# A fused cross-attention and mixture-of-experts kernel: one program block instead of two, with a reordered set-up, an interleaved hand-over and split last scatters

## What was changed

Both phases become one block without a barrier between them, and the PSUM banks are declared once and used by both. Set-up: the relative bias is loaded third on the SyncE queue, the value bias arrives already broadcast by a DMA, the query and key weights and biases are laid out on the host so that two large and two small DMAs load them, ScalarE runs one exponential early, and the mirroring moves ahead of the first projection, copied out group by group. Hand-over: the tokens of the first two shared steps are loaded near the end of the attention, the first step's high and low parts are made in its last rounds, and TensorE runs two groups of that step before the last sequence's transposes and the last logits. End: the last step's ScalarE half starts when half of `y_ps` is done, VectorE no longer waits for ScalarE in any expert step, and of the last four scatters two wait for ScalarE's half alone. The computation itself is the same.

```diff
 
             def load_constants():
-                sp.dma_start(bv_row[:, :], bv.rearrange("(a n) -> a n", a=1)).then_inc(bv_ld, 16)
+                sp.dma_start(bias_in[:, :, :], bass.AP(rel.tensor, 0, [[1, P], [RELS, H], [1, S]])).then_inc(rel_ld, 16)
                 sp.dma_start(wv_s[:, :, :], wv.rearrange("(c p) n -> p c n", p=P)).then_inc(const_ld, 16)
+                sp.dma_start(bv_all[:, :], bass.AP(bv.tensor, 0, [[0, P], [1, D]])).then_inc(bv_ld, 16)
                 sp.dma_start(gate_s[:, :, 0:E], gate.rearrange("(c p) n -> p c n", p=P)).then_inc(const_ld, 16)
-                with nc.allow_non_contiguous_dma(reason="a bias vector is spread over the partitions once"):
-                    for dst, src in ((bq_s, bq), (bk_s, bk)):
-                        for g in range(G):
-                            sp.dma_start(dst[32 * g:32 * g + 32, :], src.rearrange("(g m r) -> g r m", g=G, m=DC)[g]
-                                         ).then_inc(const_ld, 16)
-
-            def load_bias():
-                win = bass.AP(rel.tensor, 0, [[1, P], [RELS, H], [1, S]])
-                sp.dma_start(bias_in[:, :, :], win).then_inc(rel_ld, 16)
 
...
                 if isinstance(b, int) and b == -5:
-                    load_constants()
-                if live(b + 4):
+                    load_ctx(0, 0)
+                elif live(b + 4) and not (isinstance(b, int) and b == -4):
                     load_ctx(b + 4, s + 4)
                 if isinstance(b, int) and b == -4:
-                    load_bias()
+                    load_constants()
+                if isinstance(b, int) and b == B - 8:
+                    for n in range(2):
+                        for k in range(4):
+                            sp.wait_ge(x2T_st[k], 16 * (n + 1))
+                        sp.dma_start(sh.inp[n][:, :, :].rearrange("p b (c t) -> p b c t", c=DC), xT_d[:, 4 * n:4 * n + 4]
+                                     ).then_inc(sh.x_ld[n], 16)
...
             store_logits(B - 1)
-            for s in range(2):
-                sp.wait_ge(x1_st[s], 16 * B // 2)
-                sp.wait_ge(x2_st[s], 16 * B // 2)
-            for s in range(4):
-                sp.wait_ge(x2T_st[s], 16 * B // 4)
-            sp.wait_ge(lg_st, 16 * B // 4)
...
-            def broadcast_bias():
-                pool.wait_ge(bv_ld, 16)
-                pool.partition_broadcast(bv_all[:, :], bv_row[0:1, :], channels=P).then_inc(const_pool, 1)
-                pool.wait_ge(const_pool, 2)
-
             def keep_residual(b, s):
+                if isinstance(b, int) and b == 0:
+                    pool.wait_ge(bv_ld, 16)
                 pool.wait_ge(x_ld[s % 4], 16 * rounds(b, s, 4))
                 wait(pool, x1_done, b - 3)
...
-            pe.wait_ge(const_pool, 1)
+            pe.wait_ge(sh.ident_made, 1)
...
@@ -460,15 +442,17 @@
                     weigh_values(b - 1, s - 1)
                 if live(b):
                     probs_T(b, s, 1)
+                if isinstance(b, int) and b == -2:
+                    mirror_bias()
                 if live(b + 2):
                     project_qk(b + 2, s + 2)
                 if live(b - 1):
                     outputs_back(b - 1, s - 1)
-                if s == 2 and live(b - 3):
+                if s == 2 and live(b - 3) and below(b, B):
                     logits(b - 3)
                 if live(b + 1):
                     project_v(b + 1, s + 1)
-                if live(b - 2):
+                if live(b - 2) and below(b, B + 1):
                     rows_T(b - 2, s - 2)
                 if live(b):
                     probs_T(b, s, 3)
@@ -476,14 +460,22 @@
 
             batches(pe, body)
...
+            def scores_read():
+                for g in range(G):
+                    pe.wait_ge(max_done[g], GH * B)
+
+            tail.scores_read = scores_read
+            tail.rows_T = lambda: rows_T(B - 1, 3)
+            tail.logits = lambda: logits(B - 1)
+
         @block.scalar
         def _(act):
-            for m in range(DC):
-                for dst, src in ((wq_s, wq), (wk_s, wk)):
-                    for c in range(DC):
-                        act.dma_start(dst[:, c, m * P:(m + 1) * P].rearrange("p (g r) -> p g r", g=G),
-                                      src[c * P:(c + 1) * P].rearrange("p (g m r) -> p m g r", g=G, m=DC)[:, m]
-                                      ).then_inc(const_ld, 16)
+            for dst, src in ((wq_s, wq), (wk_s, wk)):
+                act.dma_start(dst[:, :, :], src.rearrange("(c p) n -> p c n", p=P)).then_inc(const_ld, 16)
+            act.dma_start(bq_s[:, :], bq).then_inc(const_ld, 16)
+            act.dma_start(bk_s[:, :], bk).then_inc(const_ld, 16)
+            act.wait_ge(par0, 4)
+            act.activation(warm[:, :], ppow[:, :], ACT.Exp)
...
+                if isinstance(b, int) and b == B - 1:
+                    first_tokens_hi()
+
+            def first_tokens_hi():
+                act.wait_ge(sh.x_ld[0], 16)
+                act.activation(sh.xhi[0][:, :, :].rearrange("p c (b t) -> p c b t", t=S),
+                               sh.inp[0][:, :, :].rearrange("p b (c t) -> p c b t", c=DC), ACT.Copy
+                               ).then_inc(sh.xhi_done, 1)
...
             def keep_bias():
-                dve.wait_ge(flipped, 1)
                 for g in range(G):
+                    dve.wait_ge(flipped, g + 1)
                     last = dve.tensor_copy(nbias[:, g, :, :], s_ps[g][:, :, :])
                 last.then_inc(nbias_done, 1)
...
-                if isinstance(b, int) and b == -1:
-                    keep_bias()
                 if live(b + 1):
                     add_bias_and_max(b + 1, s + 1, 0)
                     add_bias_and_max(b + 1, s + 1, 1)
@@ -660,11 +658,14 @@
                     probs_out(b, s, 1)
                 if live(b + 1):
                     add_bias_and_max(b + 1, s + 1, 2)
+                if isinstance(b, int) and b == -3:
+                    constants()
+                if isinstance(b, int) and b == -2:
+                    keep_bias()
+                    queries_and_keys(0, 0)
                 if live(b + 3):
                     norm_in(b + 3, s + 3)
-                if isinstance(b, int) and b == -2:
-                    constants()
-                if live(b + 2):
+                if live(b + 2) and at_least(b, -1):
                     queries_and_keys(b + 2, s + 2)
...
+                if isinstance(b, int) and b == B - 1:
+                    first_tokens_lo()
+
+            def first_tokens_lo():
+                dve.wait_ge(sh.xhi_done, 1)
+                dve.tensor_tensor(sh.xlo[0][:, :, :].rearrange("p c (b t) -> p c b t", t=S),
+                                  sh.inp[0][:, :, :].rearrange("p b (c t) -> p c b t", c=DC),
+                                  sh.xhi[0][:, :, :].bitcast(fp32).rearrange("p c (b t) -> p c b t", t=S),
+                                  ALU.subtract).then_inc(sh.xlo_done, 1)
 
...
-            load_tokens(0, 0)
+                sp.wait_ge(sh.lo_done, 3 * e + k + 1)
+                sp.dma_start(sh.raw[k][:, :].rearrange("p (c n) -> p c n", c=DC if k < 2 else FC),
+                             w_src[k][e].rearrange("(c p) n -> p c n", p=P)).then_inc(sh.loaded[k], 16)
+
+            for s in range(2):
+                sp.wait_ge(sh.x1_st[s], 16 * B // 2)
+                sp.wait_ge(sh.x2_st[s], 16 * B // 2)
+            for s in range(4):
+                sp.wait_ge(sh.x2T_st[s], 16 * B // 4)
+            sp.wait_ge(sh.lg_st, 16 * B // 4)
             sp.dma_start(logit[:, :, :], lg_d.rearrange("i (j e) t -> (i j) e t", e=LW)[:, 0:E, :]).then_inc(lg_ld, 16)
-            load_tokens(1, 1)
             load_residual(0, 0)
             for k in range(3):
...
-            pool.memset(ident[:, :], 0.0).then_inc(ident0, 1)
+            pool.wait_ge(step, 1)
             pool.iota(first_row[:, :], pattern=[[0, 1]], base=0, channel_multiplier=S).then_inc(rows_made, 1)
-            pool.wait_ge(ident0, 1)
-            pool.affine_select(out=ident[:, :], in_=ident[:, :], compare_op=ALU.not_equal, fill=1.0,
-                               base=0, pattern=[[-1, P]], channel_multiplier=1).then_inc(ident_made, 1)
...
                 pool.wait_ge(ya_done, ready)
-                pool.wait_ge(yb_done, ready)
+                if not (isinstance(n, int) and n == SH + E * Q - 1):
+                    pool.wait_ge(yb_done, ready)
 
                 if q == 0:
                     for s in range(2):
                         wait(pool, y_st[s], before)
                 for r in range(R):
+                    if r == R // 2 and isinstance(n, int) and n == SH + E * Q - 1:
+                        pool.wait_ge(yb_done, ready)
                     pool.indirect_dma_start(
...
-            pe.wait_ge(ident_made, 1)
...
+                    if r == R // 2 - 1 and isinstance(n, int) and n == SH + E * Q - 1:
+                        last.then_inc(yh_done, 1)
```

(140 more changed lines are left out.)

36 lines of the change are left out of this document (11 added, 25 removed).

## The computation

```python
x = x + xattn(layernorm(x), ctx_1024)        # 16 heads of 16, bias rel_emb[:, i - j + 124], softmax
h = layernorm(x)
scores = softmax(h @ gate_w.T).transpose(0, 2, 1)
topk_w, topk_idx = top_k(scores, 16)         # 16 tokens for each of 16 experts, in each sequence
x_tok = take_along_axis(h, topk_idx)
eo = (gelu(x_tok @ Wg[e].T) * (x_tok @ Wu[e].T)) @ Wd[e].T * topk_w
out = x + zeros.at[topk_idx].add(eo) + (gelu(h @ Ws_g.T) * (h @ Ws_u.T)) @ Ws_d.T
```

## Baseline

| what | value |
| --- | --- |
| median of 3 runs | 2810.51 us |
| lowest and highest | 2808.17 and 2813.86 us |
| profiled execution, own time | 2817.05 us |
| its span in the profile | 2815.3 us |
| TensorE matmul busy | 2714.2 us (96%) |
| VectorE busy | 1882.9 us (67%) |
| ScalarE busy | 1537.5 us (55%) |
| GpSimd busy | 1236.7 us (44%) |
| mean granted TensorE clock | 0.992 of full speed |

### Its profile

One profiled execution on the slowest core, in us unless ns is written; L12 is line 12 of the kernel. 1 busy time (PEld: TensorE's weight loads), 2 busy tenths in 40 slices (PEclk: granted clock), 3 DMA queues, 4 the chain that ended last, 5 costly groups with the idle time before them and its releaser, 6 DMA issues.

```text
span 2815.3 us, 68314 instructions
## 1 busy us (share of the span) xinstructions
PE 2714.2 (96%) x22048; PEld 2315.1 (82%) x22048; DVE 1882.9 (67%) x6924; ACT 1537.5 (55%) x3845; POOL 1236.7 (44%) x1440
## 2 busy tenths in 40 slices
PE   7999999999999999899999999999999999999997
PEld 6777777777777777688888888888888888888886
DVE  6999999999999998566444445555555555555552
ACT  4788888888888888343333333333333333333332
POOL 2444444444444444000000016666666666666663
PEclk9999999999999999899999999999999999999998
DMA  3222222222222222422322224444444444444432
GB/s 97 76 79 76 82 79 78 79 80 79 76 81 79 78 78 67 140 90 94 105 93 89 89 83 106 84 84 84 84 83 85 83 84 83 83 83 84 83 65 34
DMA packets 226673, 234.95 MB, mean 83 GB/s; under 512 B 26481, under 2 KB 205426, under 8 KB 226418
## 3 DMA queue, kind: packets, MB, share of 16 engines
q1 hardware_dynamic: 173170, 165.49, 18.4%
q0 software_dynamic: 49152, 67.14, 14.5%
q10 hardware_dynamic: 4224, 0.52, 0.1%
HBM read 130.31 MB, written 102.76 MB: 83 GB/s over the span
## 4 chain that ended last, share of the span: by engine, by line
PE 59%; POOL 0%; issue 0%; DMA 0%; DVE 0%; ACT 0%; DVEq 0%; ACTq 0%; POOLq 0%
PE y_ps L944 19%; PE g_ps L927 19%; PE u_ps L927 19%; PE x_ps L912 2%; POOL out L870 0%; DMA inp<-normed_rows_transposed 0%; DVE xlo L1135 0%; ACT xhi L980 0%; DVE hlo L1156 0%; DVE h L1149 0%; ACT hhi L1009 0%; ACT g L1003 0%; DVE yo L1170 0%; ACT yo L996 0%; DVEq L696 0%
## 5 line engine op out<-in xcount | busy, mean ns | idle before, releaser
L518 ACT ACTIVATE pr<-sc,nmax 128x128 f32<-128x128 f32 x2048 | 651.2, 396 | 0.0
L870 POOL DMA_INDIRECT out<-yo,idx x256 | 416.5, 1627 | 305.3 <-DVE yo L1170 221.6
L854 POOL DMA_INDIRECT inp<-normed_rows,idx x256 | 284.4, 1111 | 445.6 <-DVE xlo L1135 331.6
L1003 ACT ACTIVATE g<-g_ps 128x512 f32<-128x512 f32 x384 | 229.0, 596 | 452.2 <-PE u_ps L927 452.1
L598 DVE CUSTOM_DVE_ANT_0 sc<-s_ps,nbias 128x128 f32<-128x128 f32 x2048 | 460.6, 285 | 21.7 <-issue 12.2
L1156 DVE TENSOR_TENSOR hlo<-h,hhi 128x512 fp32r<-128x512 f32 x384 | 266.8, 695 | 272.5 <-ACT hhi L1009 272.5
L1009 ACT ACTIVATE hhi<-h 128x512 fp32r<-128x512 f32 x384 | 242.7, 632 | 364.1 <-DVE h L1149 364.1
L944 PE MATMUL y_ps<-whi,hhi 128*128 128x256 f32 x1536 | 427.8, 279 | 2.8 <-DVE hlo L1156 2.8
L944 PE MATMUL y_ps<-whi,hlo 128*128 128x256 f32 x1536 | 427.6, 278 | 0.0
L944 PE MATMUL y_ps<-wlo,hhi 128*128 128x256 f32 x1536 | 427.5, 278 | 0.0
L1149 DVE TENSOR_TENSOR h<-u_ps,g 128x512 f32<-128x512 f32 x384 | 264.6, 689 | 215.3 <-ACT g L1003 214.9
(11 more groups left out here) (105 smaller groups left out, 4828.1 us busy)
## 6 DMA issues: line engine op xcount, KB each, us to landing
xt<-in_x SPq DMA_DIRECT2D x128, 128.0 KB, 2.0
ct<-in_ctx SPq DMA_DIRECT2D x128, 128.0 KB, 2.1
x_rows<-x SPq DMA_DIRECT2D x128, 128.0 KB, 1.7
normed_rows<-x SPq DMA_DIRECT2D x128, 128.0 KB, 1.7
normed_rows_transposed<-x2T SPq DMA_DIRECT2D x128, 128.0 KB, 1.7
inp<-normed_rows_transposed SPq DMA_DIRECT2D x32, 512.0 KB, 5.3
res<-x_rows SPq DMA_DIRECT2D x32, 512.0 KB, 4.7
out<-yo SPq DMA_DIRECT2D x32, 512.0 KB, 3.3
```

The source lines that it names most:

```text
L518: act.activation(pr[s % 2][:, g, j, :], sc[s % 2][:, g, j, :], ACT.Exp, bias=nmax[s % 2][:, g, j:j + 1], scale=-1.0).then_inc(exp_done[g], 1)
L854: pool.indirect_dma_start(out=inp[q % 2][:, r, :], out_offset=None, in_=xn_rows, in_offset=bass.IndirectOffsetOnAxis(ap=idx_e[es][:, q * R ...
L870: pool.indirect_dma_start(out=out_rows, in_=yo[q % 2][:, r, :], in_offset=None, out_offset=bass.IndirectOffsetOnAxis(ap=idx_e[es][:, q * R ...
L1003: act.activation(act_g[f % 2][:, :], g_ps[f % 2][:, :], ACT.Gelu).then_inc(gelu_done, 1)
```

## Measured

Change in run time: -0.41%.

| | before | after |
| --- | --- | --- |
| median | 2813.78 us | 2801.15 us |
| lowest to highest | 2808.17 to 2815.59 us | 2799.27 to 2802.47 us |
| span of the profiled execution | 2815.3 us | 2799.4 us |
| mean granted TensorE clock | 0.992 | 0.996 |

The changed kernel is faster: its time over that of the kernel before is 0.9959, with a 95% interval of 0.9946 to 0.9972, some 8 to 15 us. Forecast were 18 us and a time between 2784 and 2801; the time lies just above that range.

The account below looks back on a forecast made before the run. The prediction took TensorE, busy 96% of the span, to bound the long stages, and summed start 5, hand-over 9 and end 4 to 18 us saved, giving 2792 us, 8 in 10 between 2784 and 2801.

Parts of the forecast that it names:

- three places: Start, hand-over and end, where TensorE stands idle; the change was to act on these, for 18 us in all.
- Start: Before the first scores: broadcast gone, relative bias issued some 5 us earlier, first scores near 21 instead of 26.41; 5 us less.
- Hand-over: Attention to feed-forward: early tokens, two groups in the gap, no load, conversion or barrier; 6 to 11 us sooner, 9 taken.
- The interleaving: At the hand-over: two groups (24 matmuls, some 5.5 us) fill TensorE's 3.66 us wait for the last normed rows.
- that wait: At the hand-over: the third group waits for ScalarE's last rows, logits, table load and first gelu, until 1139.7.
- End: Last scatters: two of four begin while TensorE still works, so the last is issued about 4 us sooner.
- the prediction's first one: Long stages: bound by TensorE, busy 96% of the span; the change leaves their matmuls alone. No size given for them.
- the strongest way to no gain: Late constants and conversions delay the last normed rows, clock stays low: time near 2812; within 0.2% 0.05, slower 0.02.

## Looking back

### Why the forecast was too large

The main cause of the gain is the idle time of TensorE that the change takes out at three places. With the feed-forward tiles of the kernel before moved to the addresses of the changed one, so that both keep the same pace, the spans are 2816.4 and 2799.4 us: 17 us. By the times it is 0.9959 / 1.0019 = 0.9940, also about 17 us, and with both intervals some 12 to 21. Forecast were 18 us; measured were 12.6, by medians of 2813.78 and 2801.15. The missing 5 us went into the steps of the long stages, whose matmuls ran at another pace because tiles had moved in SBUF.

- Start, forecast 5 us, from an earlier bias load and no broadcast: right. First scores came at 21.90 and not at 26.41, 4.5 us sooner. They then took 1.15 us, at a granted clock of 1.00, and not 2.09, at 0.50 after a wait, and late in the attention the lead was 5.9 us (5.3 against a second trace of the kernel before). The number owes something to luck: the mirroring was expected near 10 and began at 13.11, as VectorE's constants now wait for a load that is queued behind the 1 MB of bias; projections of 1.06 us each, where about 2 had been taken, made up for most of it. No run isolates the start; the traces show it.
- Hand-over, forecast 9 us, of 6 to 11: right in size, 7.8 measured (6.8 against the second trace). The interleaving, which the forecast counted as filling a gap, contributed nothing: with the last rows and logits put back ahead of the two groups, the first `y_ps` began at 1147.77 instead of 1148.29. The third group has to wait for ScalarE's copies, table load and gelu until 1134.74, and TensorE begins at a granted clock of 0.50 (1.2 GHz) once more. The forecast did name that wait, but did not ask what would be left of the interleaving behind it.
- End, forecast 4 us: right in the mechanism. From the last `y_ps` to the last scatter it is 15.21 us in the first trace of the kernel before and 10.30 in the changed kernel, 4.9 less; but 1.3 of these are the clock's. TensorE waits 2.80 us ahead of that `y_ps` in each trace, and what it is granted behind the wait varies: 0.79 in that first trace (48 matmuls in 7.08 us), 1.00 in the second trace of the same kernel (5.74 us), which has 13.87 us. Against that one, at 1.00 in both, the change gains 3.6. With this part alone put into the kernel before, the end took 11.69 us, and the time was 1.0002 of the kernel before (0.9991 to 1.0014): the gain does not show in the time.
- The step that failed is the prediction's first one: that the change leaves TensorE's matmuls alone in the long stages, so that only the three places count. It leaves them alone in the program but not in SBUF. Sharing tiles across the phases moved every feed-forward tile, and with the addresses the pace changed: an expert step takes 17.43 us instead of 17.34, a shared one 16.56, where the kernel before takes 16.45 or 16.66. With nothing but these addresses changed, the kernel before became slower by 0.19% (0.09 to 0.28), 5 us. That is about the difference between the 17 us of the three places and the 12.6 that were measured, and the sum had no term for it. Most of the rest of the distance from 2792 to 2801.15 is the base: the sum started from a median of 2810.51, and five runs of the kernel before gave 2813.78.
- As the strongest way to no gain the prediction named late normed rows and a low clock through the first steps. The constants did come late, but most of the loss there was made up; the clock was at 0.62 over the first 3 us of the two groups that run ahead of the last rows and at 0.50 for 5 us at the third, against 0.50 for 5 us at the start of the steps before the change, and at 0.99 to 1.00 from then on.
- The times before hid part of this. The kernel before takes one of two paces in its shared steps, 16.45 us in an execution of 2807.44 and 16.66 in one of 2817.05, which fits a median that moves with the executions that happen to be taken (2810.51 of the first three, 2813.78 of five). So the price of the moved tiles depends on which pace they are compared with: from the first `y_ps` to the last it is 1631.4 us in the changed kernel, 1628.5 in the execution of 2817.05 and 1621.8 in that of 2807.44. All five traces with the tokens' parts at the new addresses have 16.56.

What of the addresses matters is open. It isn't the order of the PSUM banks (with the order of before put back the changed kernel has steps of 16.56 and 17.43), and not the addresses of the operands of `y_ps` alone (5.66 us with the weights, `hhi` and `hlo` put back to their old addresses). The tokens' parts, `inp` and the other tiles were not moved by themselves.

### What to carry to other kernels

When a change moves tiles in SBUF, compare the length of one step of the long stages in both traces before crediting or blaming the parts that were edited: 0.1 us in each of 64 steps cost as much here as one of the three places gave. Filling a gap on TensorE is worth only what the next group can use; follow the chain through the other engines to the group after it. Where executions of one program differ by 0.3%, look whether its steps have two lengths, and measure small parts in the trace instead of in the median.

### What the runs showed of the hardware

- The spacing of back-to-back fp32r matmuls depends on where tiles lie in SBUF, and at one placement on the execution too. In the expert steps, while TensorE waits for nothing, it is 113.8 ns with 256 columns (5.46 us / 48) and 229 with 512 (11.01 / 48) at the old addresses, 117.9 (5.66 / 48) and 227 (10.89 / 48) at the new ones. In the shared steps of the kernel before `y_ps` has either 5.47 or 5.66 us, by the execution. The Trainium skill, page "TensorE: Matmul & The Clock Gate", section "Back-to-back issue gap", gives N / 2.4 + 2.5 ns for an isolated matmul of N columns, by which I estimate 109 and 216 ns here, and says that for large N this is too much for a stream (131 ns at 512 columns); the traces lie above both, and the measurement decides. The same page of the Trainium skill, section "Step-by-step: what each phase is for", says that loading the next weights doesn't steal SBUF read bandwidth from the running matmul; no run here shows whether that is where the extra nanoseconds arise.
- Behind a load of 1 MB in windows of 512 bytes the queue that issued it was held up: the next DMA on it took 4.08 us to issue, where others of that queue took 0.4 to 0.5, and a 16 KB constant three places behind it landed at 11.7. The length is not fixed: behind the same load, issued later and after other transfers in the kernel before, the next issue took 1.43 us.
- TensorE's clock after a wait isn't the same each time: behind the same wait of 2.80 us before the last product it was granted at 1.00 in the changed kernel, 0.64 with the end's part of the change alone and 0.50 with the last rows ahead of the first groups (each over 24 matmuls), and in two executions of the kernel before at 0.79 and 1.00 (over 48).
